# The opening and the Hadamard stage of an adaLN transformer layer: modulation loaded first with weights stationary, first columns of Wq and Wk split apart, first FFN slice's weights turned in the Hadamard banks

**Profiler page.** One profiled execution on the slowest core, in us unless ns is written; L12 is line 12 of the kernel. 1 busy time (PEld: TensorE's weight loads), 2 busy tenths in 40 slices (PEclk: granted clock), 3 DMA queues, 4 the chain that ended last, 5 costly groups with the idle time before them and its releaser, 6 DMA issues.

```text
span 1029.5 us, 15026 instructions
## 1 busy us (share of the span) xinstructions
PE 972.5 (94%) x5337; PEld 731.5 (71%) x5337; DVE 681.7 (66%) x1115; ACT 431.2 (42%) x1026; POOL 336.6 (33%) x443
## 2 busy tenths in 40 slices
PE   4899989999999999876899999999999999999998
PEld 2666666566666666654688888888888888888886
DVE  5788787798787796876445555545545455545788
ACT  4388888888888886355211111111111111111100
POOL 1479588587797767653200000000000000000000
PEclk9899999999999999887999999999999999999999
DMA  9102400502202601510521120210302102100242
GB/s 336 69 1 93 133 12 22 198 30 77 68 12 94 215 2 63 203 43 1 122 41 21 27 35 1 42 21 3 55 4 41 21 1 41 21 1 1 82 133 92
DMA packets 109482, 63.84 MB, mean 62 GB/s; under 512 B 89224, under 2 KB 90060, under 8 KB 107872
## 3 DMA queue, kind: packets, MB, share of 16 engines
q1 hardware_dynamic: 106592, 56.56, 19.5%
q10 hardware_dynamic: 2688, 6.29, 1.6%
q0 software_dynamic: 128, 0.03, 0.0%
HBM read 47.11 MB, written 15.75 MB: 61 GB/s over the span
## 4 chain that ended last, share of the span: by engine, by line
PE 50%; DVE 1%; issue 0%; DVEq 0%
PE bank L1676 34%; PE bank L1694 16%; PE bank L1162 1%; DVE gab L1792 1%; DVE arena L1796 0%; DVE act_f L1748 0%; DVE pair_x_hi L1754 0%; DVEq L1795 0%; DVE pair_x_lo L1756 0%; DVEq L1736 0%; DVEq L1746 0%
## 5 line engine op out<-in xcount | busy, mean ns | idle before, releaser
L1723 ACT ACTIVATE act_f<-bank,ffn_scale 128x512 f32<-128x512 f32 x64 | 44.1, 689 | 400.6 <-PE bank L1676 400.6
L931 DVE TENSOR_REDUCE neg_max<-bank 128x1 f32<-128x512 f32 x256 | 158.8, 682 | 53.4 <-PE bank L508 53.2
L690 ACT ACTIVATE probs<-bank,neg_max 128x512 f32<-128x512 f32 x256 | 174.7, 698 | 15.7 <-DVE neg_max L931 15.1
L1748 DVE SCALAR_TENSOR_TENSOR act_f<-bank,ffn_scale,act_f 128x512 f32<-128x512 f32 x64 | 48.0, 750 | 181.0 <-PE bank L1676 180.9
L671 ACT ACTIVATE probs_t<-bank 128x128 f32<-128x128 f32 (+3 forms) x256 | 106.4, 445 | 45.6 <-PE bank L532 45.4
L532 PEld LDWEIGHTS bank<-ident,probs 128*128 128x128 f32 x640 | 74.6, 141 | 69.3 <-issue 54.2
L532 PE MATMUL bank<-ident,probs 128*128 128x128 f32 x640 | 106.5, 281 | 4.2 <-ACT ht_f L641 2.4
L1089 POOL TENSOR_SCALAR_AFFINE_SELECT probs_t<-probs_t 128x128 f32<-128x128 f32 x256 | 82.2, 332 | 79.4 <-ACT probs_t L671 77.7
L1767 DVE TENSOR_TENSOR arena<-bank,arena 128x512 f32<-128x512 f32 x112 | 77.2, 690 | 40.5 <-PE bank L1694 37.4
L1676 PE MATMUL bank<-h_hi,wug_hi 128*128 128x512 f32 x256 | 100.4, 392 | 1.8 <-DVEq L1736 1.8
L1676 PE MATMUL bank<-h_lo,wug_hi 128*128 128x512 f32 x256 | 100.2, 392 | 0.0
(11 more groups left out here) (229 smaller groups left out, 1796.3 us busy)
## 6 DMA issues: line engine op xcount, KB each, us to landing
tile_a<-in_L_attn_x SPq DMA_DIRECT2D x4, 1024.0 KB, 6.6
wdn<-in_L_ffn_W_down SPq DMA_DIRECT2D x4, 1024.0 KB, 4.9
tile_b<-in_L_wmod SPq DMA_DIRECT2D x4, 1024.0 KB, 6.7
wd_d<-wdn SPq DMA_DIRECT2D x4, 1024.0 KB, 9.0
raw_ug<-in_L_ffn_W_up SPq DMA_DIRECT2D x28, 128.0 KB, 3.0
raw_ug<-in_L_ffn_W_gate SPq DMA_DIRECT2D x28, 128.0 KB, 3.1
raw_dn<-wd_d SPq DMA_DIRECT2D x56, 64.0 KB, 2.3
attn_d<-attn_out SPq DMA_DIRECT2D x12, 256.0 KB, 2.0
```

The costliest lines, as they stand in the source:

```text
L690: nc.scalar.activation(probs[:, u % HG, :], s_bank[u % HG][:], ACT.Exp, bias=neg_max[:, m % 2, u:u + 1], accum_out=row_sum[:, m % 2, u:u + ...
L931: nc.vector.tensor_reduce(neg_max[:, m % 2, u:u + 1], s_bank[h][:], AX.X, ALU.max, negate=True).then_inc(s["neg_max_done"], 1)
L1723: nc.scalar.activation(act_f[:, ib % 2, :], g_bank[ib % 2][:], ACT.Silu, scale=fs[:, 1, e * EB + ib:e * EB + ib + 1]).then_inc(s["silu_don ...
L1748: nc.vector.scalar_tensor_tensor(out=f, in0=u_bank[ib % 2][:], scalar=fs[:, 0, e * EB + ib:e * EB + ib + 1], in1=f, op0=ALU.mult, op1=ALU. ...
```

**Timings so far.**

| | us |
|---|---|
| median of 3 runs | 1028.18 |
| lowest, highest | 1027.68, 1033.32 |
| the profiled execution's own time | 1031.31 |
| its span in the profile | 1029.5 |
| TensorE matmuls busy, of the span | 972.5 (94%) |
| VectorE busy | 681.7 (66%) |
| ScalarE busy | 431.2 (42%) |
| GpSimd busy | 336.6 (33%) |
| mean granted TensorE clock | 0.978 |

**Task.**

```python
mod = (silu(c) @ wmod).reshape(4, 6, 1, 512)             # c: 4 x 512
sa, ca, ga, sb, cb, gb = (mod[:, i] for i in range(6))    # ga, gb: size at least 0.25
h = layernorm(x) * (1 + ca) + sa
x = x + ga * attention(h, Wq, bq, Wk, bk, Wv, bv, Wo, bo) # RoPE on q and k; softmax, then the causal mask
h = layernorm(x) * (1 + cb) + sb
z = fwht(h * SU_ug) / 64
z = silu((z @ W_gate.T) * s_gate) * ((z @ W_up.T) * s_up)
x = x + gb * ((fwht(z * SU_dp) / 64) @ W_down.T * s_down)
```

**Modification.** In the first stage, the loads go in the order x, the modulation's weights, 128 columns each of Wq and Wk, the remaining 384 columns of both, Wv. The modulation is made by 32 products with 128 by 128 pieces of its weights stationary and the 4 columns of silu(c) moving, so that it comes out as columns in one bank; the ScalarE copies and the small transposes of its rows go. The first 128 columns of Wq and Wk are split in operations of their own, ahead of the rest; q and k of step 0 are projected in turn, block by block. The rotation's last addition for q of step 0 goes from GpSimd to VectorE, the split of Wk's remaining columns behind the rotation, and the low part of Wv behind the first reductions of step 0. The rope tables, and the load of batch 1, wait for other loads than before. In the second stage, weight steps 0 to 3 each have one of the four Hadamard banks and stand ahead of the second transposes on TensorE; ScalarE evacuates the second transposes ahead of the third normalization; the other steps are spread between the later batches.

```diff
...
@@ -317,7 +318,7 @@
                 sp.dma_start(rows[at:at + KB, :], a[name].rearrange("(r p) -> r p", p=P)).then_inc(s["rows_loaded"], 16)
-            sp.wait_ge(mod01_loaded[KB - 1], 16)
+            sp.wait_ge(s["head_loaded1"], 16)
             for i, table in enumerate(("cos", "sin")):
@@ -350,6 +351,7 @@
 
+            sp.wait_ge(s["w_loaded2"], 16)
             load_x(1)
@@ -417,10 +419,7 @@
                 parts = ((wt_hi, ht_hi), (wt_hi, ht_lo), (wt_lo, ht_hi))
-                if kind in "qk" and m == 0:
-                    passes = [(kb, wt, h) for kb in range(KB) for wt, h in parts[:2]] + [(kb,) + parts[2] for kb in range(KB)]
-                else:
-                    passes = [(kb, wt, h) for kb in range(KB) for wt, h in parts]
+                passes = [(kb, wt, h) for kb in range(KB) for wt, h in parts]
                 if lo == 0:
@@ -448,16 +447,14 @@
                         pe.wait_ge(s["wo_split"], KB)
-                    elif m == 0:
-                        pe.wait_ge(s["w_split_hi"], w + 1)
-                    if (kind, m) == ("v", 0):
+                    elif kind in "qk" and m == 0:
+                        pe.wait_ge(s["head_lo"], w + 1)
+                    elif kind in "qk" and m == 1 or (kind, m) == ("v", 0):
                         pe.wait_ge(s["w_split_lo"], w + 1)
                 for i in range(lo, hi):
                     kb, wt, h = passes[i]
-                    if kind == "q" and m == 0 and i < 2 * KB and i % 2 == 0:
+                    if kind == "q" and m == 0 and i % 3 == 0:
                         pe.wait_ge(s["ht_split"], ht_ready(0, kb))
-                    if kind in "qk" and m == 0 and i == 2 * KB:
-                        pe.wait_ge(s["w_split_lo"], w + 1)
                     if kind == "v" and m and m % G == 0 and i % 3 == 0:
@@ -540,24 +537,16 @@
                 pe.wait_ge(mod01_loaded[kb], 16)
-                for n in range(2):
-                    ins = nc.tensor.matmul(s_bank[1][n * HS:(n + 1) * HS, :], silu_c[:, kb, :],
-                                           mod_w01[:, kb, n * H:(n + 1) * H], start=kb == 0, stop=kb == KB - 1)
+                for n in range(2 * KB):
+                    ins = nc.tensor.matmul(s_bank[1][:, n * B:(n + 1) * B], mod_w01[:, kb, n * P:(n + 1) * P],
+                                           silu_c[:, kb, 0:B], start=kb + n == 0,
+                                           stop=(kb, n) == (KB - 1, 2 * KB - 1))
             ins.then_inc(s["mod_psum"], 1)
-            norm_transposes(0, 0)
-            norm_transposes(0, 1)
-            pe.wait_ge(s["mod_rows"], 2)
-            for n in range(2):
-                for kb in range(KB):
-                    rs = slice(n * HS, n * HS + B)
-                    ins = nc.tensor.transpose((vo, pr)[n][:, kb * B:(kb + 1) * B],
-                                              mod_w[rs, 0, kb * P:(kb + 1) * P], t["ident"][rs, rs])
-                ins.then_inc(s["modc_psum"], 1)
-
-            norm_transposes(0, 2)
-            norm_transposes(0, 3)
-            project("q", 0, 0, 3 * KB)
-            project("k", 0, 0, 3 * KB)
+            for kb in range(KB):
+                norm_transposes(0, kb)
+            for kb in range(KB):
+                project("q", 0, 3 * kb, 3 * kb + 3)
+                project("k", 0, 3 * kb, 3 * kb + 3)
             project("q", 1, 0, 3 * KB)
@@ -608,27 +597,28 @@
                 act.wait_ge(s[f"w_loaded{w}"], 16)
-                nc.scalar.activation(w_hi[w][:], w_raw[w], ACT.Copy).then_inc(s["w_split_hi"], 1)
-
-            def load_w(w, name):
-                act.dma_start(w_raw[w], a[name].rearrange("(k p) n -> p k n", p=P)).then_inc(s[f"w_loaded{w}"], 16)
+                nc.scalar.activation(w_hi[w][:, :, w_rest[w]], w_raw[w][:, :, w_rest[w]], ACT.Copy).then_inc(s["w_split_hi"], 1)
+
+            def split_head_hi(w):
+                act.wait_ge(s[f"head_loaded{w}"], 16)
+                nc.scalar.activation(w_hi[w][:, :, 0:P], w_raw[w][:, :, 0:P], ACT.Copy).then_inc(s["head_hi"], 1)
+
+            def load_w(w, name, cols, loaded):
+                act.dma_start(w_raw[w][:, :, cols], a[name].rearrange("(k p) n -> p k n", p=P)[:, :, cols]).then_inc(
+                    s[f"{loaded}{w}"], 16)
 
             act.dma_start(xt[:], x_by_batch[0]).then_inc(s["x_loaded"], 16)
-            load_w(0, "L0_attn_Wq")
             for kb in range(KB):
                 act.dma_start(mod_w01[:, kb, :], a["L0_wmod"][kb * P:(kb + 1) * P, 0:2 * H]).then_inc(mod01_loaded[kb], 16)
-            load_w(1, "L0_attn_Wk")
-            load_w(2, "L0_attn_Wv")
+            for w, name in enumerate(("L0_attn_Wq", "L0_attn_Wk")):
+                load_w(w, name, slice(0, P), "head_loaded")
+            for w, name in enumerate(("L0_attn_Wq", "L0_attn_Wk", "L0_attn_Wv")):
+                load_w(w, name, w_rest[w], "w_loaded")
             act.wait_ge(s["cols_psum"], 1)
             act.wait_ge(s["c_zero"], 2)
             nc.scalar.activation(silu_c[:, :, 0:B], s_bank[0][:, R_C:R_N].rearrange("p (b k) -> p k b", b=B),
                                  ACT.Silu).then_inc(s["silu_done"], 1)
             nc.scalar.activation(inv_t[:, 0:NT], t["neg_half"][:], ACT.Exp)
-            split_hi(0)
-            act.wait_ge(s["mod_psum"], 1)
-            for n in range(2):
-                rs = slice(n * HS, n * HS + B)
-                nc.scalar.activation(mod_w[rs, 0, :], s_bank[1][rs, :], ACT.Copy).then_inc(s["mod_rows"], 1)
@@ -690,16 +680,18 @@
 
+            split_head_hi(0)
             act.wait_ge(s["modc_done"], 2)
             evac_norm(0, 0)
-            evac_norm(0, 1)
-            split_hi(1)
-            evac_norm(0, 2)
-            evac_norm(0, 3)
-            split_hi(2)
+            split_head_hi(1)
+            for kb in range(1, KB):
+                evac_norm(0, kb)
+            split_hi(0)
             act.wait_ge(s["bias_scaled"], 1)
             evac_qk(0, 0)
             evac_qk(0, 1)
+            split_hi(1)
+            split_hi(2)
@@ -741,7 +733,14 @@
                 dve.wait_ge(s["w_split_hi"], w + 1)
-                nc.vector.tensor_tensor(w_lo[w][:], w_raw[w], w_hi[w][:].bitcast(F32), ALU.subtract).then_inc(s["w_split_lo"], 1)
+                cols = w_rest[w]
+                nc.vector.tensor_tensor(w_lo[w][:, :, cols], w_raw[w][:, :, cols], w_hi[w][:, :, cols].bitcast(F32),
+                                        ALU.subtract).then_inc(s["w_split_lo"], 1)
+
+            def split_head_lo(w):
+                dve.wait_ge(s["head_hi"], w + 1)
+                nc.vector.tensor_tensor(w_lo[w][:, :, 0:P], w_raw[w][:, :, 0:P], w_hi[w][:, :, 0:P].bitcast(F32),
+                                        ALU.subtract).then_inc(s["head_lo"], 1)
@@ -892,24 +891,27 @@
                                     ALU.mult).then_inc(s["bias_scaled"], 1)
-            split_lo(0)
-            dve.wait_ge(s["modc_psum"], 2)
-            shift, scale = (out[:, 0:KB * B].rearrange("p (k b) -> p k b", k=KB) for out in (vo, pr))
+            dve.wait_ge(s["mod_psum"], 1)
+            shift, scale = (s_bank[1][:, n * KB * B:(n + 1) * KB * B].rearrange("p (k b) -> p k b", k=KB) for n in range(2))
             nc.vector.tensor_copy(t["modc"][:, 0, :, :], shift).then_inc(s["modc_done"], 1)
             nc.vector.tensor_scalar(t["modc"][:, 1, :, :], scale, 1.0, None, ALU.add).then_inc(s["modc_done"], 1)
-            for kb in range(KB):
+            split_head_lo(0)
+            split_norm(0, 0)
+            split_head_lo(1)
+            for kb in range(1, KB):
                 split_norm(0, kb)
+            split_lo(0)
+            dve.wait_ge(s["tables_loaded"], 16 * 2)
+            for which in range(2):
+                rope_swap(0, which)
+                rope_sin(0, which)
+                dve.wait_ge(s["sin_done"], which + 1)
+                dve.wait_ge(s["cos_done"], which + 1)
+                if which:
+                    dve.wait_ge(s["rotated"], 1)
+                nc.vector.tensor_tensor(qk_rot[:, 0, which, :], qk_rot[:, 0, which, :], qk_swap[:, which, :],
+                                        ALU.add).then_inc(s["rotated"], 1)
             split_lo(1)
-            dve.wait_ge(s["tables_loaded"], 16 * 2)
-            rope_swap(0, 0)
-            rope_sin(0, 0)
-            split_lo(2)
-            rope_swap(0, 1)
-            rope_sin(0, 1)
-            dve.wait_ge(s["sin_done"], 2)
-            dve.wait_ge(s["cos_done"], 2)
-            dve.wait_ge(s["rotated"], 1)
-            nc.vector.tensor_tensor(qk_rot[:, 0, 1, :], qk_rot[:, 0, 1, :], qk_swap[:, 1, :], ALU.add).then_inc(s["rotated"], 1)
@@ -937,6 +939,7 @@
                         if m == 0:
+                            split_lo(2)
                             for tt in range(NT):
@@ -1109,8 +1112,6 @@
                 rope_cos(0, which)
-                if which == 0:
-                    rope_add(0, which)
@@ -1215,7 +1216,7 @@
         modc_bank = h_bank[0:2]
-        prep_bank = y_bank
```

(40 more changed lines are left out.)

**Estimate beforehand.** The prediction took TensorE to bound the kernel nearly everywhere, with only its idle or slow-clock time at the start and around the Hadamard stage winnable: 1028.2 - 1.2 - 6 = 1021 us, between 1016 and 1025.5.

**After the run.** Run time went up by 0.64%.

| | before | after |
|---|---|---|
| median, us (13 runs each) | 1027.99 | 1034.86 |
| lowest, highest | 1025.78, 1033.32 | 1033.34, 1036.81 |
| ratio to before, 95% interval | | 1.0064 (1.0053 to 1.0075) |
| span of the profiled execution | 1029.5 | 1031.9 |
| mean granted TensorE clock | 0.978 | 0.988 |

The changed kernel is slower by 6.9 us. So sizes are taken from medians, and the traces tell where they arise.

What follows compares the result with a forecast made beforehand.

Steps and rivals of the forecast that it cites:

- the price of a pass: First-stage modulation: 64 weight-stationary passes at 52 ns, taken from eight small transposes, some 3.4 us, hidden in part under loads.
- the first scores: First stage: the first attention scores were expected near 29 us instead of 36.92.
- Wv's split behind the reductions: First stage: v's projection waits for Wv's low part, after reductions (2.49 us), a rope step (about 1.4) and the split (2.28).
- little of an earlier start would reach v's projection: First stage: of eight microseconds won, only 1 to 1.5 reach the work that keeps TensorE busy from there on.
- The second stage, with the Hadamard transform: Between last attention output and first FFN matmul: three shorter TensorE waits and less slow-clock time, 6 us in all.
- the first wait: Second stage: TensorE's 5.00 us wait for ScalarE's evacuation of the second transposes shrinks by 3, VectorE passing on 1.
- the second: Second stage: TensorE's 3.32 us wait for the split of the slice's weights in a two-bank ring vanishes.
- the third: Second stage: TensorE's 4.58 us wait for the split of the down weights shrinks by about 3.
- gain of clock: Second stage: some less slow-clock time of TensorE, counted within the 6 us without a size of its own.
- Faster: Whole kernel: the outcome of a shorter time than before, given a chance of 0.76.
- slower: Whole kernel, chance 0.04; strongest way: weight loads 0.14 us and more each, v 5 us later, Hadamard 3 less, ending at 1030.
- the sum for the start: First stage: 29 + 1.3 + 2.5 + 1.4 + 2.3, putting v's projection at about 36.5 to 37 instead of 38.06.

**Why the prediction was wrong.**

The prediction was 1021 us (1016 to 1025.5); the kernel takes 1034.86, where the kernel before takes 1027.99. The main cause of the loss is the modulation with its weights stationary: 64 passes (32 fp32 products, two passes each) of one 128-column weight load and 4 moving columns took 13.81 us, at TensorE's lower clock. With the old products alone put back the kernel took 1027.96 us, 6.9 less, as much as the whole measured loss.

- **The step that failed: the price of a pass.** I took 52 ns from the eight small transposes, which load 4 rows of weights, and so 3.4 us for 64. They took 216 ns each, 13.81 us in all. The only thing that could have hidden them was the loads, and with silu earlier the 64 passes still took 13.81 us. Nor is it contention: two windows of two microseconds amid the passes (length, busy time and count of TensorE, its loads, VectorE, ScalarE and GpSimd, then granted clock, DMA share, GB/s) count the same 11 passes, with the DMA engines full and with them idle:

```profile
16.00:18.00 2.00, 2.00 (x11) 2.00 (x11) 0.00 (x0) 0.00 (x0) 0.00 (x0) 1.00 1.06 380
...
22.00:24.00 2.00, 2.00 (x11) 2.00 (x11) 0.00 (x0) 0.00 (x0) 0.00 (x0) 1.00 0.02 7
```

```profile
27.19 1.95 PE L477 MATMUL bank<-ident,tile_a 128*128 128x128 f32 x8
```

```profile
15.89 1.10 PE L480 MATMUL bank<-ident,tile_a 128*128 128x128 f32 x8
...
445.50:447.47 1.97, 1.97 (x9) 1.97 (x10) 1.94 (x4) 1.39 (x2) 0.00 (x0) 0.50 0.35 133
```

  And in the kernel with the modulation's old products, whole loads and an early split of Wv all put back, whose first recorded rise is at 12.68 us, the loads of the old products come 0.85 us apart ahead of it and 0.43 behind it:

```profile
12.02 0.18 PEld L541 LDWEIGHTS bank<-wdn,silu_c 128*32 128x32 f32 x2 [0.67 <-issue]
12.78 0.11 PEld L541 LDWEIGHTS bank<-wdn,silu_c 128*32 128x32 f32 x2 [0.58 <-issue]
13.21 0.11 PEld L541 LDWEIGHTS bank<-wdn,silu_c 128*32 128x32 f32 x2 [0.32 <-issue]
```

  The 52 ns, in contrast, were read at 17.25 us of the kernel before, behind its first rise at 13.97. The clock is only a part of the error: scaled as the transposes are, from 1.95 to 1.10, the 64 passes would take 7.8 us at the upper level, an estimate and still more than twice 3.4. No run had them there.
- **A term that was missing: who issues the loads.** I counted only the arrival of the modulation's weights. ScalarE issues them, and with Wq and Wk in two transfers each it was held in issuing until 11.89 us (5.91 before), so silu came at 13.28 instead of 9.07. With whole loads alone the kernel took 1031.23 us, 3.6 less. The two errors, 10.4 us in the passes and 4.2 in silu, are the 14.6 us by which the first scores missed their forecast (43.61 us, forecast 29).
- **Wv's split behind the reductions: size right, role wrong.** I put v's projection 7.5 us behind the start of the scores, and it was 7.63. I booked that against a gain of 8 us in the scores, which instead lost 6.7 (43.61 against 36.92). With the split moved ahead, the kernel took 1030.49 us, 4.4 less.
- **That little of an earlier start would reach v's projection: right in kind.** I forecast 1 to 1.5 us of eight. With these three losses undone the scores came 2.7 us earlier than before and v's projection not at all (38.08 against 38.06); there it waited for the split of Wv behind that of Wk, not behind the reductions.
- **The second stage, with the Hadamard transform: the way right, the near size in part luck.** Forecast 6 us; its part of the change alone brought 7.4 (1020.78 us). But the forecast's own terms, 3 less 1 for the first wait, 3.3 for the second and 3 for the third, add up to 8.3 us before any gain of clock, and not to 6. Measured in the changed kernel, the wait ahead of the second transposes went from 5.00 to 0.43 with 2.60 returned on VectorE, 2.0 net as forecast; the wait for the up and gate weights went from 3.32 to 1.06, now ahead of the first Hadamard product; the waits for the two down blocks went from 4.58 and 1.57 us to one of 3.87, 2.3 less and not 3; and the wait for the low part of its input ahead of the second Hadamard product grew from 0.65 to 1.60. In all TensorE stood idle 4.5 us less, not 8.3. The rest went with the clock: the stage's mean granted clock rose from 0.82 to 0.90, and the same 229 recorded matmuls took 56.73 us instead of 59.74. I had it as a small term.
- **The chances.** Faster got 0.76 and slower 0.04, though the sum for the start rested on one price carried over from another shape.

In sum, 7.4 us won by the second stage's part and 14.1 lost by the first stage's. The passes, the split loads and the late split of Wv, each put back alone, give 6.9 + 3.6 + 4.4 = 14.9 us, and together they bring the kernel to 1019.41 us. By one trace each, some 2 us of the 14.1 do not lie in the first stage: with the first stage's part of the change the second stage itself took 70.3 us, without it 68.3, at a lower clock (0.90 against 0.95).

**What to carry to other kernels.**

Take the price of a matmul from rows with the same stationary shape, type and clock: a fast row with few weight rows and few moving columns says nothing of a full 128 by 128 load in fp32. With few moving columns, making the small operand stationary and moving the wide one was the cheaper form here (6.58 us against 13.81), even though small transposes must follow; the wide operand stationary in halves of 64 columns took 7.00 and needs none. Before reading a clock at the start of a trace, set a known shape's duration beside it. When an engine both issues transfers and computes, count its issue time as work on its own path. And a split moved out of the way of one consumer lands ahead of another: find the first instruction from which the bound engine never idles again, and ask only what comes ahead of that.

**What the runs showed of the hardware.**

- A pass of a 128 by 128 fp32 weight load and 4 moving columns took 216 ns at the lower clock (64 in 13.81 us, in three kernels alike). In halves of 64 columns, written to alternate halves of the bank's partitions, a pass took 55 ns, also at the lower clock (128 in 7.00 us; the first recorded rise is at 26.67 us, 6.1 us behind them). The Trainium skill, "TensorE: Matmul & The Clock Gate", section "The mechanism", says that a load overlaps running products only where their row groups differ. Both halves here use all 128 rows, and yet two passes with their loads start within 7 ns of each other; the measurement decides. Which part of the gain comes from that and which from the shorter loads was not isolated.
- While TensorE made such passes, in full or in halves, its clock did not rise in any of the four kernels that had them: the first recorded rise came 3.3 to 6.1 us behind the last pass (30.66 us in the changed kernel, whose passes end at 27.32). In the four kernels with 512 moving columns it rose amid the products: at 13.97 us in the kernel before, whose products run from 10.75 to 15.96.
- Issuing a transfer from ScalarE took 0.5 us as a rule, but 2.70 and 3.35 us for two of the later ones of the changed kernel and 2.71 us for the last of the kernel with whole loads. In the trace of the kernel before, which issued the same whole matrices in another order, none took over 0.8 us; with the same first stage and only the second stage's part of the change, one took 1.06. What holds the issue was not isolated.
